# The second normalisation's statistics made by ScalarE in two passes, in place of VectorE's batch-norm statistics

## What was changed

For all images but the last, VectorE no longer makes the statistics of `t2`. ScalarE goes over each of the four blocks of tokens once for the sum (Identity with an accumulated output), GpSimd makes the negative mean from the sums, ScalarE goes over the blocks again for the sum of squared differences (Square, with the negative mean as bias and an accumulated output), and GpSimd makes the inverse deviation and the shift from those. What the two passes write besides goes to tiles that nothing reads. The places of several pieces of work in the loop move by some fills. The last image keeps VectorE's statistics.

```diff
--- before.py
+++ after.py
@@ -764,13 +764,15 @@
     QUADS = HEADS // 4
     SLOTS = 4
     S1_BANKS = 3
-    TURN_ATTENDED, READ_ATTENDED = ((4, 0), (4, 3)), ((4, 1), (4, 4))
-    BACK = ((5, 1), (5, 3), (6, 1), (6, 3))
-    RESIDUAL = ((5, 4), (6, 4), (6, 1), (6, 2), (7, 1), (7, 2), (7, 3))
-    NORM = ((0, 3), (0, 4), (1, 0), (1, 1))
-    TURN_NORMED, READ_NORMED = ((1, 2), (2, 0)), ((1, 3), (2, 1))
-    GATE_PRODUCT, READ_GATES, TURN_GATES, EXP_GATES = (2, 3), (2, 4), (3, 1), (3, 3)
-    GATES = ((3, 2), (3, 4), (4, 0), (4, 1))
+    TURN_ATTENDED, READ_ATTENDED = ((4, 1), (4, 4)), ((4, 2), (5, 0))
+    BACK = ((5, 2), (5, 4), (6, 1), (6, 3))
+    RESIDUAL = ((6, 0), (6, 4))
+    SUMS = ((6, 3), (6, 4), (7, 1), (7, 2))
+    SQUARES = ((7, 4), (0, 0), (0, 1), (0, 2))
+    NORM = ((1, 0), (1, 1), (1, 2), (1, 3))
+    TURN_NORMED, READ_NORMED = ((1, 4), (2, 2)), ((2, 0), (2, 3))
+    GATE_PRODUCT, READ_GATES, TURN_GATES, EXP_GATES = (3, 0), (3, 1), (3, 3), (4, 0)
+    GATES = ((3, 4), (4, 1), (4, 2), (4, 3))
     ROW_LOADS = 16 * MAX_PARTS * (P // SQ)
     ROUTED = FIRST_IMAGES * E
     REST = B * E - ROUTED
@@ -785,7 +787,7 @@
     v_loaded = [sems.sem(f"v_loaded{i}") for i in range(2)]
     mrow_loaded = [sems.sem(f"mrow_loaded{i}") for i in range(2)]
     names = ("gateT_done gateT_ready minus_ones mx_clear s1_done max_done max_turned mrow_step mrow_ready s2_done e_done masked pv_done "
-             "oT_ready oq_done o_step o_read x1b_loaded aT_done aT_ready y_done t2_ready t2_step mv2_ready rstd2_step rstd2_ready "
+             "oT_ready oq_done o_step o_read x1b_loaded aT_done aT_ready y_done t2_ready t2_step mv2_ready sums_ready nmean_ready squares_ready rstd2_step rstd2_ready "
              "u2_ready u2T_done u2T_ready gate_done gate_step gate_ready gate_exp t2_stored u2_stored "
              "routed_in max_step routed_out rows_ready rest_in rest_ready")
     s = named(**{n: sems.sem("at_" + n) for n in names.split()})
@@ -808,6 +810,10 @@
         stats = m.sb("ln2_stats", [P, NB, 6])
         mv = m.sb("ln2_mv", [P, NB, 2])
         rstd = m.sb("ln2_rstd", [P, NB])
+        total = m.sb("ln2_sum", [P, NB])
+        nmean = m.sb("ln2_nmean", [P, NB])
+        squares = m.sb("ln2_squares", [P, NB])
+        seen = [m.sb(f"tokens_seen{i}", [P, C], BF16) for i in range(2 * NB)]
         shift = m.sb("ln2_shift", [P, NB])
         u2 = m.sb("ln2_u", [P, NB, C])
         u2T = m.sb("ln2_uT", [P, KC, N])
@@ -1120,6 +1126,22 @@
                 act.wait_ge(s.gate_step, 4 * b + 2)
                 nc.scalar.activation(gate[:, :, :], gate[:, :, :], ACT.Exp).then_inc(s.gate_exp, 1)
 
+            def sum_up(b, t):
+                if t % 2 == 0:
+                    act.wait_ge(s.t2_ready, 2 * b + t // 2 + 1)
+                if b >= 1:
+                    act.wait_ge(s.nmean_ready, b)
+                nc.scalar.activation(seen[t][:, :], t2[:, t, :], ACT.Identity, accum_out=total[:, t:t + 1])\
+                    .then_inc(s.sums_ready, 1)
+
+            def square(b, t):
+                if t == 0:
+                    act.wait_ge(s.nmean_ready, b + 1)
+                    if b >= 1:
+                        act.wait_ge(s.rstd2_ready, b)
+                nc.scalar.activation(seen[NB + t][:, :], t2[:, t, :], ACT.Square, bias=nmean[:, t:t + 1],
+                                     accum_out=squares[:, t:t + 1]).then_inc(s.squares_ready, 1)
+
             def norm(b, t):
                 if t == 0:
                     act.wait_ge(s.rstd2_ready, b + 1)
@@ -1148,6 +1170,12 @@
                                          scale=DK ** -0.5).then_inc(s.e_done, 1)
                     if b >= 1 and (j, f) in READ_ATTENDED:
                         read_turned(b - 1, READ_ATTENDED.index((j, f)))
+                    if b >= 1 and (j, f) in SUMS:
+                        sum_up(b - 1, SUMS.index((j, f)))
+                    if b >= 1 and (j, f) == SQUARES[0]:
+                        square(b - 1, 0)
+                    if b >= 2 and (j, f) in SQUARES[1:]:
+                        square(b - 2, SQUARES.index((j, f)))
                     if b >= 2 and (j, f) in NORM:
                         norm(b - 2, NORM.index((j, f)))
                     if b >= 2 and (j, f) in READ_NORMED:
@@ -1159,6 +1187,8 @@
 
             def end():
                 read_values(B - 1, QUADS - 2)
+                for t in range(1, NB):
+                    square(B - 2, t)
                 for t in range(NB):
                     norm(B - 2, t)
                 read_normed(B - 2, 0)
@@ -1226,7 +1256,7 @@
                     dve.wait_ge(s.t2_ready, 2 * b + t // 2 + 1)
                     nc.vector.bn_stats(stats[:, t, :], t2[:, t, :]).then_inc(s.t2_step, 1)
                 else:
-                    dve.wait_ge(s.t2_step, NB * (b + 1))
+                    dve.wait_ge(s.t2_step, NB)
                     for t in range(NB):
                         last = nc.vector.bn_aggr(mv[:, t, :], stats[:, t, :])
                     last.then_inc(s.mv2_ready, 1)
@@ -1289,7 +1319,7 @@
                 for i in range(2):
                     residual(B - 1, i)
                 gates(B - 2, 0)
-                for i in range(2, len(RESIDUAL)):
+                for i in range(2, 7):
                     residual(B - 1, i)
                 for f in range(1, len(GATES)):
                     gates(B - 2, f)
@@ -1317,8 +1347,19 @@
 
         @block.gpsimd
         def _(pool):
+            def negative_mean(b):
+                wait_apart(pool, s.sums_ready, NB * (b + 1), keep.passed)
+                nc.gpsimd.tensor_scalar(nmean[:, :], total[:, :], -1.0 / C, None, ALU.mult).then_inc(s.nmean_ready, 1)
+
+            def deviation_of_squares(b):
+                pool.wait_ge(s.squares_ready, NB * (b + 1))
+                link = chain(pool, s.rstd2_step, 2, b)
+                link(nc.gpsimd.tensor_scalar(rstd[:, :], squares[:, :], 1.0 / C, LN_EPS, ALU.mult, ALU.add))
+                link(nc.gpsimd.tensor_tensor(rstd[:, :], rstd[:, :], keep.minus_half[:, 0:NB], ALU.pow))
+                nc.gpsimd.tensor_tensor(shift[:, :], nmean[:, :], rstd[:, :], ALU.mult).then_inc(s.rstd2_ready, 1)
+
             def inverse_deviation(b):
-                wait_apart(pool, s.mv2_ready, b + 1, keep.passed)
+                wait_apart(pool, s.mv2_ready, 1, keep.passed)
                 link = chain(pool, s.rstd2_step, 2, b)
                 nc.gpsimd.tensor_scalar(shift[:, :], mv[:, :, 0], -1.0, None, ALU.mult)
                 link(nc.gpsimd.tensor_scalar(rstd[:, :], mv[:, :, 1], LN_EPS, None, ALU.add))
@@ -1339,8 +1380,10 @@
             def mask(b, j):
 
                 for f in range(FILLS):
-                    if (j, f) == (0, 0) and b >= 2:
-                        inverse_deviation(b - 2)
+                    if (j, f) == (7, 3) and b >= 1:
+                        negative_mean(b - 1)
+                    if (j, f) == (0, 3) and b >= 2:
+                        deviation_of_squares(b - 2)
                     fill = EXP_FILLS[of_quad(j, f)[1]]
                     wait_apart(pool, s.e_done, FILLS * (PAIRS * b + j) + f + 1, keep.passed)
                     cols = [col for _, _, col in fill]
@@ -1368,7 +1411,7 @@
             for quad in range(2):
                 split_max(0, quad)
             def end():
-                inverse_deviation(B - 2)
+                deviation_of_squares(B - 2)
                 inverse_deviation(B - 1)
 
             images(step, end)(pool)
```

## What the kernel has to compute

```python
def _ln_t(v, eps=1e-05):
    m = jnp.mean(v, axis=-1, keepdims=True)
    s = jnp.var(v, axis=-1, keepdims=True)
    return (v - m) / jnp.sqrt(s + eps)

x = _L0_conv_ref(x, ...)                      # convolution block
t = _to_tokens(x)                             # [16, 512, 256]
t = t + _L1_attn_ref(_ln_t(t), ...)           # 16 heads of 16, causal
t = t + _L1_ffn_ref(_ln_t(t), ...)            # 8 experts, top 128 tokens, hidden 1024
x = _from_tokens(t, x)
```

## Where the time went without the edit

| | before |
|---|---|
| median of 3 runs | 1982.86 us (1982.07 to 1986.67) |
| the profiled execution, its own time | 1981.02 us |
| its span in the profile | 1979.2 us |
| TensorE matmuls busy | 1812.9 us (92%) |
| VectorE busy | 1281.3 us (65%) |
| ScalarE busy | 1002.7 us (51%) |
| GpSimd busy | 868.8 us (44%) |
| granted TensorE clock, mean | 0.967 |

### Profiler output for the unedited kernel

The page is one execution under the profiler, slowest core; times in us unless marked ns, Lnnn a source line. Parts: engine busy times, 40 slices in busy tenths (PEclk is TensorE's granted clock), DMA queues, the critical chain, the costliest instruction groups (busy, mean ns, idle before and its releaser), DMA issues. The chain is left out here.

```text
span 1979.2 us, 34096 instructions
## 1 busy us (share of the span) xinstructions
PE 1812.9 (92%) x12221; PEld 1300.6 (66%) x12221; DVE 1281.3 (65%) x3962; ACT 1002.7 (51%) x1810; POOL 868.8 (44%) x1329
## 2 busy tenths in 40 slices
PE   5999999977999999999999858899999999999995
PEld 3677777752444444444444448798988888988985
DVE  4566666647888888888888779455555545555553
ACT  1555555532667666666666543444444545444430
POOL 3455555553444444444444232344444444444521
PEclk9999999987999999999999869899999999999997
DMA  2266666674445454454554221233333333232366
GB/s 71 94 216 218 218 216 218 214 255 142 138 133 149 138 151 140 136 150 137 149 140 130 97 96 22 64 65 65 68 69 67 75 64 86 43 86 45 49 168 218
DMA packets 181696, 247.41 MB, mean 125 GB/s; under 512 B 29197, under 2 KB 144406, under 8 KB 175383
## 3 DMA queue, kind: packets, MB, share of 16 engines
q1 hardware_dynamic: 155604, 210.74, 34.7%
q0 software_dynamic: 24576, 33.57, 10.3%
q10 hardware_dynamic: 1348, 0.93, 0.2%
HBM read 127.20 MB, written 117.44 MB: 124 GB/s over the span
## 5 line engine op out<-in xcount | busy, mean ns | idle before, releaser
L1188 DVE CUSTOM_DVE_ANT_0 sums_seen<-s_ps,future 128x512 bf16<-128x512 f32 (+3 forms) x1024 | 451.8, 486 | 100.5 <-PE s_ps L946 93.7
L1147 ACT ACTIVATE prob<-s_ps 128x512 f32<-128x512 f32 x640 | 367.3, 604 | 238.5 <-PE s_ps L962 236.4
L1355 POOL TENSOR_SCALAR_AFFINE_SELECT prob<-prob 128x256 f32<-128x256 f32 (+1 forms) x640 | 231.1, 363 | 355.6 <-ACT prob L1147 351.5
L1511 POOL DMA_INDIRECT acc<-out,rows x128 | 202.1, 1579 | 414.2 <-DVE out L1757 404.2
L1573 PE MATMUL out_ps<-w_part,h_part 128*128 128x256 f32 x3072 | 366.3, 280 | 10.9 <-DVE out_part L1754 10.4
L1555 PE MATMUL h_ps<-exT_part,w_part 128*128 128x512 f32 x1536 | 365.0, 397 | 11.2 <-issue 5.9
L1573 PEld LDWEIGHTS out_ps<-w_part,h_part 128*128 128x128 f32 x3072 | 358.9, 190 | 12.5 <-DVE out_part L1754 11.8
L1555 PEld LDWEIGHTS h_ps<-exT_part,w_part 128*128 128x128 f32 x1536 | 290.3, 191 | 74.8 <-DVE exT_part L1705 6.2
L1630 ACT ACTIVATE h_raw<-h_ps,b 128x512 f32<-128x512 f32 x256 | 176.6, 690 | 321.3 <-issue 221.4
L1729 DVE TENSOR_TENSOR h_part<-h_raw,h_part 128x512 fp32r<-128x512 f32 x256 | 176.5, 693 | 183.8 <-ACT h_part L1630 183.4
L946 PE MATMUL s_ps<-k_stack,q_stack 96*128 96x512 bf16 (+3 forms) x1024 | 252.5, 308 | 22.4 <-PEq L298 10.0
(11 more groups left out here) (206 smaller groups left out, 2363.8 us busy)
## 6 DMA issues: line engine op xcount, KB each, us to landing
qk_dram<-qk_parts SPq DMA_DIRECT2D x64, 384.0 KB, 3.4
q_stack<-qk_dram SPq DMA_DIRECT2D x32, 768.0 KB, 6.3
k_stack<-qk_dram SPq DMA_DIRECT2D x32, 768.0 KB, 8.7
qk_dram<-qk_parts SPq DMA_DIRECT2D x64, 256.0 KB, 3.4
v_dram<-v_out SPq DMA_DIRECT2D x16, 1024.0 KB, 5.9
v<-v_dram SPq DMA_DIRECT2D x16, 1024.0 KB, 5.7
w_raw<-in_W SPq DMA_DIRECT2D x16, 1024.0 KB, 5.9
x_in<-in_x SPq DMA_DIRECT2D x16, 512.0 KB, 6.7
```

What stands on the lines that cost most here:

```text
L1147: nc.scalar.activation(prob[:, j % SLOTS, f, :], s2_ps[:, (j * FILLS + f) % 2, :], ACT.Exp, scale=DK ** -0.5).then_inc(s.e_done, 1)
L1188: last = nc.vector.tensor_tensor_reduce(spare[2 * bank + n][:, 0:size], s1_ps[:, bank, col:col + size], keep.future[:, N - size:N], 1.0, M ...
L1355: nc.gpsimd.affine_select(out=block, in_=block, compare_op=ALU.is_ge, fill=0.0, base=0, pattern=[[0, len(cols)], [1, P]][2 - len(block.sha ...
L1511: pool.indirect_dma_start(out=keep.acc[:, :], out_offset=bass.IndirectOffsetOnAxis(ap=rows[slot][:, G * g + i:G * g + i + 1], axis=0), in_ ...
```

## A guess before measuring

TensorE was taken to set the attention stage's pace; +0.8 us net an image, 12 us in fifteen, less 2 to 5 us for relief elsewhere and the last image, made +7 us: 1990 us, range 1974 to 2003.

## On the chip

The edit cost 0.69% of the run time.

| | before | after |
|---|---|---|
| median | 1983.2 us (1982.07 to 1986.67, 4 runs) | 1997.91 us (1996.72 to 1999.72, 4 runs) |
| ratio | | 1.0069, 95% interval 1.0053 to 1.0085 |
| the profiled execution, its own time | 1981.02 us | 1999.72 us |
| its span in the profile | 1979.2 us | 1997.9 us |
| VectorE busy | 1281.3 us | 1257.8 us |

The kernel became slower by 0.69%, or 14.7 us between the medians. The two profiled executions stand 18.7 us apart; they tell where the time went, the medians how much it is.

What follows compares the result with a forecast made beforehand.

Steps and rivals of the forecast that it cites:

- 12 us, less 2 to 5: Whole kernel: +0.8 us net an image over fifteen, less VectorE's relief elsewhere and the last image's normalisation, giving +7 us.
- TensorE sets the pace: Attention stage: TensorE's busy time has few holes; four groups of waits make nearly all, 9.6 us in 287 us.
- ScalarE's run at the turn of the image: From last sums to third square passes stand in a row; the third score product's exponential ends some 0.9 us late.
- the cost of a pass: ScalarE's eight added passes: 0.49 us pitch plus 0.20 us read, about 0.69 us each, 5.5 us more an image.
- VectorE's relief can't be won in the same stretch: VectorE's old holes, at most 0.64 us an image, lie where TensorE waits for ScalarE, so can't be won as well.
- the relief coming through whole: Rival: two score banks absorb ScalarE's run and VectorE's relief comes through whole, giving 1974 us; chance of faster 0.25.
- The gain forecast in the last image: Last image's normalisation no longer waits behind VectorE's picks; with VectorE's relief elsewhere it gives back 2 to 5 us.

## Review

### Why the prediction was right in direction and range, and half the size

The forecast was a slower kernel, 1990 us in a range of 1974 to 2003; measured were 1997.9 us after 1983.2, a loss of 14.7 us where the sum had 7 (12 us, less 2 to 5, of which it took the lower end). In what follows a place (j, f) is a step of the attention's loop, fill f of pair of heads j, which every engine goes through in this order.

**The main cause is a place that the change moved, not the statistics.** VectorE's sum of attention and tokens went from (5, 4) to (6, 0), while TensorE's next product of the projection back, which writes to the bank that the sum has to empty first, stayed at (6, 1): the sum stands one fill ahead of it in place of two. TensorE's wait for it grew from 0.17 to 0.81 us an image. With that product put one fill later, at (6, 2), and all else as in the change, the wait was gone and the kernel took 1984.2 us, as long as before (ratio 1.0007, 0.9991 to 1.0023). With all places moved and the statistics left on VectorE it took 1997.2 us. The change of engine in itself is thus worth 0.7 us of the 14.7, at these places.

**So the direction came out right by luck in the main.** The forecast had it from the statistics, and with the statistics changed and that one product placed later the kernel is not slower. Its range held by its width, from 9 us faster to 20 us slower.

**TensorE sets the pace, so its waits are the price: right.** Four waits were read before: for VectorE's maxima of the scores, for the normalised tokens, for the tokens with the attention added, and for ScalarE's exponentials. They sum to 1.37 us an image before and 2.64 after, +1.27; the pitch of the images, from one load of the tokens to the next, grew by 1.14 (41.07 to 42.21).

**The step that failed: the sum had terms for the statistics alone.** It costed what left VectorE and what came to ScalarE, and put the other pieces' new places at nothing without a reason. Two of the three grown waits are those of places. The first is the wait for the tokens above. The second is TensorE's for the normalised tokens, which it turns: 0.39 us before and 1.00 after. It is 0.99 us with VectorE's statistics at the moved places, and 1.00 with ScalarE's passes left out, so neither engine's statistics make it. Where it comes from can be read in the traces, but no run tests it:

```profile
798.45 0.66 PE L989 MATMUL o_ps<-ident,oT 128*128 128x128 f32 x4
...
799.91 0.85 PE L976 MATMUL o_ps<-prob,v 128*32 128x384 f32 x8
...
801.70 0.66 PE L1024 MATMUL back_ps<-ident,ln_u 128*128 128x128 f32 x4 [0.39 <-ACT ln_u L1128]
```

```profile
810.94 0.43 PE L982 MATMUL o_ps<-prob,v 128*32 128x128 f32 x8
...
812.91 0.66 PE L1030 MATMUL back_ps<-ident,ln_u 128*128 128x128 f32 x4 [0.99 <-ACT ln_u L1150]
```

The first is of the kernel before, the second of the one after. ScalarE makes its four normalising passes with exponentials between them, about 1.0 us a fill in both. From the exponential ahead of them, for which ScalarE itself waited for TensorE (797.55 and 808.85), to the turn it takes 4.15 us before and 4.06 after. TensorE's own work filled 3.76 us of that before, with a turn of the attention's values (0.66 us) and products with the values of 0.64 and 0.85 us; at the new places it is 3.07 us, with products of 0.85 and 0.43 us only. So TensorE comes earlier and waits longer. What putting this piece back would give was not tried.

**ScalarE's run at the turn of the image: right in place and size, for partly other reasons.** Where one image's loop ends and the next begins, ScalarE's passes for the statistics stand in a row, and the exponential that the third score product waits for was to end some 0.9 us late and hold TensorE there; TensorE waited 0.83. But the passes' share is smaller: with them left out the wait was still 0.37 us, against 0.17 before. With VectorE's statistics at the same places there was no such wait in the list, so it appears as TensorE no longer loses time to VectorE. And the cost of a pass was mis-sized: 0.69 us was forecast, a pass and a read of the accumulated output one after the other, 5.5 us an image. Measured starts lie 0.49 us apart for a square (805.63 to the next exponential at 806.12), read included, and 0.39 for a sum (801.86 to 802.25). ScalarE's busy time grew by 50.3 us in fifteen images, 3.4 us an image. VectorE's fell by 23.5 us, 1.6 us an image, where about 2 were forecast. In all ScalarE's passes cost 8.9 us, by the kernel without them (1989.0 us).

**That VectorE's relief can't be won in the same stretch: wrong for the whole kernel, right for most of it in the images.** TensorE's waits for the maxima, 0.64 us an image, went away whole. From VectorE's statistics to none at all, at the same places, the time fell from 1997.2 to 1989.0 us, 8.2 us: what the relief is worth and what the passes cost cancel in the medians. That is why the move of the engine alone comes out at nothing there, neither at the forecast's loss nor at the 1974 us that it gave for the relief coming through whole. But the pitch fell by 0.22 us only (41.85 to 41.63), some 3 us in fourteen images, as the wait for the exponentials took most of the 0.64. With ScalarE's passes it rose by 0.58 to 42.21, 8.1 us. Within the images the change of engine thus cost 0.36 us each, 5.1 us in fourteen. The listed waits moved the same way, by -0.26, +0.46 and +0.20. Each pitch is of one execution, and where the rest of the relief comes in, outside these images, stays open; of the change of engine, 1.1 us comes back between the last two loads of the tokens (27.8 us with VectorE's statistics, 26.7 with ScalarE's passes).

**The gain forecast in the last image, where the normalisation no longer waits behind VectorE's picks of the routing: there, but outweighed.** TensorE's wait for the normalised tokens there fell from 4.7 to 3.0 us (3.5 with the places alone). But the sum moved behind two picks on VectorE, and TensorE waited 2.98 us for it: from the last but one to the last load of the tokens the trace shows 26.7 us after and 25.3 before. With the product one fill later these two waits were 1.4 and 1.1 us, and 23.8 us passed.

### What to carry to other kernels

In a loop that all engines walk in order, a diff that moves work to another engine also moves its neighbours; count for each moved piece how many steps lie between it and the piece that waits for it, before and after, and what its engine has to do first in the same step. The waiting piece may read what the other writes or, as here, write to the bank that the other empties. The sum, which stood behind maxima that themselves waited for the slow engine, had no slack left here: one step less raised the wait from 0.17 to 0.81 us in every image, and putting it right gave 13.7 us, where the statistics' change of engine came to 0.7. And list the slow engine's waits as a sum, since a wait that goes away shows only when no other has grown in the same image: of 0.64 us that VectorE's statistics had cost, 0.22 came back in the pitch.

### What the hardware showed that was not expected

The read of ScalarE's accumulated output, recorded with 195 ns after a sum and 222 ns after a square, hardly adds to the pace here: it starts before the recorded end of its pass, and the next exponential starts before the read's recorded end.

```profile
805.63 0.54 ACT L1142 ACTIVATE tokens_seen<-t,ln_nmean 128x256 bf16<-128x256 f32 x1
...
806.02 0.23 ACT L1142 ACTIVATION_READ_ACCUMULATOR tokens_seen<-t,ln_nmean 128x1 f32 x1
806.12 0.62 ACT L1169 ACTIVATE prob<-s_ps 128x512 f32<-128x512 f32 x1
```

The square is recorded with 0.54 us, and 0.39 us after its start the read begins, 0.10 us later the next exponential; pass and read together take 0.49 us of ScalarE. A normalising pass of that shape, which has no such read, takes 0.50 (811.28 to the exponential at 811.78). The Trainium skill, "Perfetto Trace Analysis", section "Optimizing Scalar/DVE Operations", says of the overhead of an instruction that its profiled latency is about twice the time for which the engine is busy, since the half in which the write is acknowledged overlaps the next instruction. The rows above agree that the record is the longer one, with 0.54 us recorded and 0.39 us to the next start. So for a run of ScalarE the recorded durations are not to be summed (0.54 + 0.23 = 0.77 us for this pass and its read); the distance of starts is what counts.
